# Early expert of a four-layer mixture kernel: weights by GpSimd's queue, two sets of differences on VectorE

### What does this kernel compute?

```python
# conditioning: a residual adapter chosen per batch row, then layer norm with gamma, beta
h = relu(hidden @ w1 + b1);  x = hidden + h @ w2 + b2
normed = (x - mean) * rsqrt(var + eps) * gamma + beta
# mixture: top-p over 8 experts, each 256 -> 1024 -> 256
probs = softmax(x @ Wr + br)
mask = cumsum(sorted_probs) < 0.8;  mask[..., 0] = True
gate = probs * keep
h = relu(einsum('bth,ehf->betf', x, W1) + b1)
y = einsum('betf,efh->beth', h, W2) + b2
out = einsum('bte,beth->bth', gate, y)
```

### What does the change do?

The loads of the early expert's two matrices and its output bias move from SyncE's queue to GpSimd's, behind the same semaphore `s_list`, and count on two other semaphores, so the first matrix can be waited for alone. GpSimd's difference of the first matrix is cut into four instructions, and that of the second one waits for the gates. The low parts of the rows (`DXl`) and of the hidden layer (`DHl`) are made by VectorE: the rows' straight from PSUM ahead of the last `scale`, the hidden layer's eight between the slot order and `columns`. The staging buffer `DST` has six places instead of four, and ScalarE doesn't copy the rows to it any more. TensorE does the rank matmuls before the hidden layer's fifth step instead of its seventh.

```diff
-        DST = XH
+        DST = X[:].rearrange("p t d -> p (t d)")[:, TPC * D:]
...
-        X0_OUT = 1
+        X0_OUT = 4
...
-        DLO = {"w1": 1, "x": 2, "w2": 3, "h": 4, "add": 12}
+        DLO = {"w1": 1, "w2": 2, "add": 3}
...
-            def dense_weights():
-                sp.wait_ge(s_list, 1)
-                e = sp.value_load(DE, min_val=0, max_val=7)
-                sp.dma_start(DR1, t["L0_w1"][bass.ds(e, 1)].rearrange("o p f -> p (o f)")).then_inc(s_cb0, 16)
-                sp.dma_start(DB2, t["L0_ffn_b2"][bass.ds(e, 1), :]).then_inc(s_cb0, 16)
-                for h in range(2):
-                    if h:
-                        sp.wait_ge(s_wg, 3)
-                    sp.dma_start(DR2[h], t["L0_w2"][bass.ds(e, 1)].rearrange("o p f -> p (o f)")[:, h * ND // 2:(h + 1) * ND // 2]
-                                 ).then_inc(s_cb0, 16)
-
-            dense_weights()
...
-            gp.wait_ge(s_cb0, 16 * CB0_IN)
+            gp.wait_ge(s_list, 1)
+            e = gp.value_load(DE, min_val=0, max_val=7)
+            gp.dma_start(DR1, t["L0_w1"][bass.ds(e, 1)].rearrange("o p f -> p (o f)")).then_inc(s_mode, 16)
+            gp.dma_start(DB2, t["L0_ffn_b2"][bass.ds(e, 1), :]).then_inc(s_rrows, 16)
+            for h in range(2):
+                if h:
+                    gp.wait_ge(s_wg, 3)
+                gp.dma_start(DR2[h], t["L0_w2"][bass.ds(e, 1)].rearrange("o p f -> p (o f)")[:, h * ND // 2:(h + 1) * ND // 2]
+                             ).then_inc(s_rrows, 16)
+
             gp.wait_ge(s_dhi, DHI["w1"])
-            gp.tensor_tensor(DW1l, DR1, DW1h.bitcast(F32), ALU.subtract).then_inc(s_dlo, 1)
+            for h in range(4):
+                part = slice(h * ND // 4, (h + 1) * ND // 4)
+                last = gp.tensor_tensor(DW1l[:, part], DR1[:, part], DW1h[:, part].bitcast(F32), ALU.subtract)
+            last.then_inc(s_dlo, 1)
+            gp.wait_ge(s_cb0, 16 * (2 * B + 1))
             for c in range(NC // 2):
                 gamma_beta(c)

-            def dense_lows():
-
-                gp.wait_ge(s_dhi, DHI["x"])
-                gp.tensor_tensor(DXl.rearrange("p k n -> p (k n)"), DST[:, 0:KD * CH],
-                                 DXh.rearrange("p k n -> p (k n)").bitcast(F32), ALU.subtract).then_inc(s_dlo, 1)
+            def dense_w2():
+
+                gp.wait_ge(s_gate, 1)
                 for h in range(2):
                     part = slice(h * ND // 2, (h + 1) * ND // 2)
                     last = gp.tensor_tensor(DW2l[:, part], DR2[h], DW2h[:, part].bitcast(F32), ALU.subtract)
                 last.then_inc(s_dlo, 1)
-                for f in range(8):
-                    gp.wait_ge(s_dhi, DHI["h"] + f)
-                    gp.tensor_tensor(DHl[:, f, :], DST[:, f % 4 * CH:(f % 4 + 1) * CH], DHh[:, f, :].bitcast(F32),
-                                     ALU.subtract).then_inc(s_dlo, 1)
...
             def dense_hidden(f):              # TensorE
                 if f == 0:
-                    pe.wait_ge(s_dlo, DLO["x"])
+                    pe.wait_ge(s_dlo, DLO["w1"])
+                    pe.wait_ge(s_xr, XLO["x"])
...
                 for f in range(8):            # dense_out on TensorE
-                    pe.wait_ge(s_dlo, DLO["h"] + f)
+                    if f == 0:
+                        pe.wait_ge(s_dlo, DLO["w2"])
+                    pe.wait_ge(s_xr, XLO["h"] + f)
...
-                if f == 6:
+                if f == 4:
                     ranks0()
...
             def dense_x():                    # ScalarE
                 act.wait_ge(s_dps, DPS["x"])
-                act.wait_ge(s_out, 16 * (NC - 1))
                 for k in range(KD):
-                    act.activation(DST[:, k * CH:(k + 1) * CH], PS[:, 4 + k, :], ACT.Copy)
                     last = act.activation(DXh[:, k, :], PS[:, 4 + k, :], ACT.Copy)
...
             def dense_hidden(f):              # ScalarE
...
-                if f >= 4:
-                    act.wait_ge(s_dlo, DLO["h"] + f - 4)
+                if f >= 6:
+                    act.wait_ge(s_xr, XLO["h"] + f - 6)
...
-            act.wait_ge(s_cb0, 16 * CB0_IN)
+            act.wait_ge(s_mode, 16 * 2)
             act.activation(DW1h, DR1, ACT.Copy).then_inc(s_dhi, 1)
...
+            act.wait_ge(s_rrows, 16 * 3)
             for h in range(2):
                 last = act.activation(DW2h[:, h * ND // 2:(h + 1) * ND // 2], DR2[h], ACT.Copy)
...
+                dense_lows()                  # VectorE, in order0
                 dve.wait_ge(s_out, 16 * (NC - 1))
                 dve.wait_ge(s_dlo, DLO["w2"])
                 link(columns(0))
...
+            def dense_lows():
+
+                for f in range(8):
+                    dve.wait_ge(s_dhi, DHI["h"] + f)
+                    lo(DHl[:, f, :], DST[:, f % 6 * CH:(f % 6 + 1) * CH], DHh[:, f, :]).then_inc(s_xr, 1)
+                dve.wait_ge(s_xr, XR0)
...
             ln(3)
+            dve.wait_ge(s_dhi, DHI["x"])
+            lo(DXl, PS[:, 4:4 + KD, :], DXh).then_inc(s_xr, 1)
             scale(3)
```

More of the change, by code:

```diff
@@ L295, in build @@
         N_SMALL = 12
-        CB0_IN = 2 * B + 5
         s_cb0 = sem("gamma_beta_in")
@@ L332, in build @@
         s_sc_sb = sem("score_row")
-        s_xr = sem("pool_rhs")
+        s_xr = sem("dense_low_or_pool_rhs")
+        XLO = {"x": 1, "h": 2}
+        XR0 = 9
         s_parg, s_phigh, s_plow = sem("pool_args"), sem("pool_high"), sem("pool_low")
@@ L760, in dense_add @@
                 gp.dma_start(XD[0:B * SEQ].rearrange("(t p) d -> p t d", p=P)[:, 0:TPC, :], X[:, 0:TPC, :]).then_inc(s_rrows, 16)
-            dense_lows()
+            dense_w2()
             dense_add()
@@ L1374, in _ @@
             pe.wait_ge(s_sc_sb, B)
-            pe.wait_ge(s_xr, 1 + NC + 1)
+            pe.wait_ge(s_xr, XR0 + 1 + NC + 1)
             for b in range(B):
@@ L1693, in dense_hidden @@
                 act.wait_ge(s_dps, DPS["h"] + f)
-                if f == 2:
+                if f == 0:
+                    act.wait_ge(s_out, 16 * (NC - 1))
                     act.wait_ge(s_lgu, NC)
-                if f >= 4:
-                    act.wait_ge(s_dlo, DLO["h"] + f - 4)
+                if f >= 6:
+                    act.wait_ge(s_xr, XLO["h"] + f - 6)
                 ps = PS[:, 4 + (f + 2) % 3, :]
-                act.activation(DST[:, f % 4 * CH:(f % 4 + 1) * CH], ps, ACT.Relu, bias=BBD[:, f:f + 1])
+                act.activation(DST[:, f % 6 * CH:(f % 6 + 1) * CH], ps, ACT.Relu, bias=BBD[:, f:f + 1])
                 act.activation(DHh[:, f, :], ps, ACT.Relu, bias=BBD[:, f:f + 1]).then_inc(s_dhi, 1)
@@ L1717, in _ @@
             e = act.value_load(DE, min_val=0, max_val=7)
+            act.wait_ge(s_cb0, 16 * (2 * B + 1))
             act.activation(BBD, B1[0][:, bass.ds(e * 8, 8)], ACT.Copy)
+            act.wait_ge(s_rrows, 16 * 3)
             for h in range(2):
```

### Where does the old version spend its time?

How to read it: one execution, slowest core, us unless ns; L and a number is a source line. 1 busy time by engine, 2 the same in 40 slices (tenths; PEclk the granted TensorE clock), 3 DMA queues, 4 the chain that set the end, 5 groups by cost and what they waited for, 6 DMA issues and landing times.

```text
span 1169.6 us, 26224 instructions
## 1 busy us (share of the span) xinstructions
PE 1011.1 (86%) x7535; PEld 949.7 (81%) x7536; DVE 912.1 (78%) x1561; ACT 642.7 (55%) x1379; POOL 560.5 (48%) x377
## 2 busy tenths in 40 slices
PE   6676999999999999999959749997968848889896
PEld 5465999999999999999946549997758845778785
DVE  6897888888888898888838778785759855866795
ACT  3624777676767676767525557672557615214221
POOL 1834388887888788888640044542057720000000
PEclk9578999999999999999976869998979969989998
DMA  6416586878787777777631267753277652030202
GB/s 209 147 39 230 185 251 206 252 220 258 210 247 225 251 222 240 232 245 227 162 73 32 70 227 265 256 166 123 90 233 248 214 183 92 14 91 24 96 14 73
DMA packets 82988, 200.09 MB, mean 171 GB/s; under 512 B 16452, under 2 KB 56917, under 8 KB 69749
## 3 DMA queue, kind: packets, MB, share of 16 engines
q1 hardware_dynamic: 59572, 156.73, 40.2%
q0 software_dynamic: 23360, 42.73, 14.7%
HBM read 165.46 MB, written 33.96 MB: 170 GB/s over the span
## 4 chain that ended last, share of the span: by engine, by line
PE 66%; DVE 11%; DMA 8%; issue 7%; ACT 2%; POOL 2%; SPq 1%; POOLq 1%; DVEq 1%; ACTq 0%
PE ps L883 21%; PE ps L884 20%; PE ps L885 20%; DMA y_rows<-w_raw,slot_rows 2%; PE ps L980 2%; DVE hidden_lo L1819 1%; DMA w_raw<-z_rows,slot_rows 1%; PE ps L895 1%; DVE featB_lo L1819 1%; DMA x_rows<-x_tok 1%; POOL w_raw L773 1%; DVE x_tok L2168 1%; DMA x_rows<-w_raw,slot_rows 1%; DMA z_tok<-y_rows 1%; DMA hidden_f<-in_L_w 1%
## 5 line engine op out<-in xcount | busy, mean ns | idle before, releaser
L1543 ACT ACTIVATE hidden_f<-ps,b_block 128x256 f32<-128x256 f32 x456 | 234.5, 514 | 175.3 <-PE ps L885 171.9
L773 POOL DMA_INDIRECT x_tok<-z_gate_rows,slot_rows x82 | 224.6, 2739 | 85.6 <-DVE block_gates L2122 61.4
L1544 ACT ACTIVATE hidden_hi<-ps,b_block 128x256 fp32r<-128x256 f32 x456 | 236.6, 519 | 0.0
L883 PE MATMUL ps<-w_hi,featA_hi 128*128 128x256 f32 (+1 forms) x676 | 195.9, 290 | 14.9 <-DVE scratch L2517 8.3
L883 PE MATMUL ps<-featB_hi,hidden_hi 128*128 128x256 f32 x672 | 192.4, 286 | 3.5 <-DVE hidden_lo L1819 3.5
L884 PE MATMUL ps<-w_lo,featA_hi 128*128 128x256 f32 (+1 forms) x676 | 194.8, 288 | 0.0
L885 PE MATMUL ps<-w_hi,featA_lo 128*128 128x256 f32 (+1 forms) x676 | 194.7, 288 | 0.0
L884 PE MATMUL ps<-featB_lo,hidden_hi 128*128 128x256 f32 x672 | 189.2, 281 | 0.0
L885 PE MATMUL ps<-featB_hi,hidden_lo 128*128 128x256 f32 x672 | 188.6, 281 | 0.0
L1819 DVE TENSOR_TENSOR hidden_lo<-hidden_f,hidden_hi 128x512 fp32r<-128x512 f32 x264 | 170.2, 691 | 15.0 <-ACT hidden_hi L1544 13.6
L801 POOL DMA_INDIRECT x_rows<-w_raw,slot_rows x82 | 136.2, 1661 | 39.1 <-issue 23.8
(11 more groups left out here) (517 smaller groups left out, 2555.5 us busy)
## 6 DMA issues: line engine op xcount, KB each, us to landing
scratch<-in_L_w SPq DMA_DIRECT2D x51, 1024.0 KB, 5.0
z_tok<-in_L_w SPq DMA_DIRECT2D x32, 1024.0 KB, 8.2
x_tok<-in_L_w SPq DMA_DIRECT2D x20, 1024.0 KB, 5.0
b_block<-in_L_ffn_b POOLq DMA_DIRECT2D x63, 128.0 KB, 6.4
scratch<-in_L_w SPq DMA_DIRECT2D x13, 512.0 KB, 4.3
z_tok<-y_rows SPq DMA_DIRECT2D x12, 512.0 KB, 5.5
z_tok<-in_L_w SPq DMA_DIRECT2D x12, 512.0 KB
z_rows<-z_tok SPq DMA_DIRECT2D x8, 512.0 KB, 2.9
```

The source lines that it names most:

```text
L773: gp.indirect_dma_start(XBL[L][:, k, tt, :], None, ZD if L else ZD0, bass.IndirectOffsetOnAxis(ap=TOK[:, q * BTT + tt:q * BTT + tt + 1], a ...
L883: nc.tensor.matmul(out, lh, rh, start=first, stop=False)
L1543: act.activation(HF[:, f // 2, part], ps, func, bias=b1)
L1544: act.activation(HTh[:, k, f // 2, part], ps, func, bias=b1).then_inc(s_hhi[L], 1)
```

### How fast was the old version?

| | |
|---|---|
| median of 3 runs | 1176.29 us (1171.84 to 1176.97) |
| the profiled execution | 1171.33 us, span 1169.6 us |
| busy share | TensorE 86%, VectorE 78%, ScalarE 55%, GpSimd 48% |
| favoured expert's number written (L2554) | 10.96 us |
| SyncE issues the first weight load (L612) | 19.15 us |
| ScalarE done with the chunk transposes before L1710 | 22.9 us |
| GpSimd's difference of the first weights (L733) | 30.51 us, 4.52 us long |
| early expert's hidden layer on TensorE, first matmul | 50.52 us |
| early expert's output layer on TensorE, first matmul | 77.06 us |
| GpSimd's store of the finished chunk, 512 KB (L760) | issued 93.38 us, landed 103.86 us |

### Did it help?

New time over old: 0.9933, so faster.

The kernel after took 1165.77 us (median of nine runs, 1162.88 to 1170.37) against 1174.22 us of the kernel before in as many runs. The ratio is 0.9933, with a 95% interval of 0.9912 to 0.9954, so 0.5 to 0.9% faster. The gain is 8.45 us by the medians and 7.9 us by the ratio. The profiled execution has a span of 1163.2 us.

The account below looks back on a forecast made before the run. Between 20 and 104 us, ScalarE's wait for the early expert's weights and VectorE's router chain stretched by GpSimd bound the kernel; 5 + 4.5 + 6.5 less 1.3 and some 4 give about 11 us: 1165 us, range 1159 to 1172.

Parts of the forecast that it names:

- The first matrix is ready when ScalarE comes free, 5 us off the front: Early expert's front: GpSimd's queue is free, first weights there at 22.9 us; with the difference cut in four, 5 us gained.
- the rival, 1179 us: GpSimd's queue: slow delivery lands the second weights near 53 us, ScalarE stands before them, about 1179 us; chance of slower 0.05.
- Three softmax operations lose 4.5 us, the comparisons 6.5, against 1.3 us for the row difference: VectorE's router chain: about 4.5 and 6.5 us shorter with GpSimd silent; row difference adds about 1.3 us ahead of softmax.
- The gates were forecast near 53 us: End of VectorE's router chain: gates come near 53 us instead of 69.2.
- Row scaling and slot order keep their 13 us, so the output layer starts near 66.5 us: VectorE behind the gates: first hidden difference near 66 us, TensorE's output layer near 66.5 us instead of 77.06.
- some 4 us for the later differences: Eight hidden differences on VectorE, only after row scaling and slot order: some 4 us taken off the gain.
- after waiting 8.1 us for VectorE's first hidden difference, as forecast: TensorE: the output layer, not the hidden layer, then waits for VectorE; first hidden difference near 66 us.
- Slot matmuls and all behind them 11 us earlier: TensorE's slot matmuls, at 90.18 us before, and all behind them shift by about 11 us.
- 1165 us: Whole kernel: predicted time 1165 us, range 1159 to 1172; chance of faster 0.84.

### Why was the prediction right, and what was smaller than forecast?

The main cause of the gain (8.45 us by the medians, 7.9 us by the ratio) is that the early expert is done earlier: its output layer starts at 68.79 us instead of 77.06, and the first block of the remaining tokens 8.9 us earlier. Two steps make it. ScalarE rounds the first weight matrix at 22.69 us instead of 28.45, because it waits for that matrix alone, loaded from an idle queue, and not for all the weights. And GpSimd no longer runs beside VectorE's router chain, whose softmax operations and comparisons shrink by 4.65 and 6.6 us. Neither part gives the whole. With only the loads, the wait and the cut difference changed the kernel took 1170.24 us against 1174.41 before (ratio 0.9963); with the loads, the wait and the first difference put back, and so only the other differences moved, it took 1173.11 us (0.999), which is not told from nothing. Together they gave 0.9933. The larger part alone falls short because it brings the finished rows up against VectorE's run of sixteen one-hots (tables of zeros and ones for the slot matmuls): GpSimd's four additions, 3.24 us before, took 14.94 us, and the store behind them was issued 4 us later than before instead of earlier. Holding the one-hots for the additions brought them to 2.77 us, moved the first block from 107.74 to 104.58 us and gave 0.9941 (0.9914 to 0.9969). That is not told from the whole change by the times; that the moved differences add something to the front with the one-hots held is seen in the trace alone, in a first block at 101.86 us. In the whole change VectorE has its first one-hots done early and waits 3.11 us for TensorE before the third expert's, and the additions take 3.22 us.

Point by point:

- *The first matrix is ready when ScalarE comes free, 5 us off the front.* Right. ScalarE did not wait, and gained 5.8 us; the first hidden matmul gained 6.7. Most of ScalarE's gain is the lone wait: with the loads put back on SyncE's queue and the first matrix still waited for alone, it started at 24.06 us. The cut in four did its part: VectorE's difference that stands beside GpSimd's took 4.03 and 4.01 us in the two kernels with GpSimd's in one piece, and 0.66 to 1.81 us in the five with it cut.
- *GpSimd's queue might deliver slowly (the rival, 1179 us).* It did not. The 1 MB load was issued at 12.62 us and needed 5.6 us to land; ScalarE was not free before 22.69. The second matrix, which the rival had landing near 53 us, was there by 23.3.
- *Three softmax operations lose 4.5 us, the comparisons 6.5, against 1.3 us for the row difference.* Right: 5.52 to 0.87 us, 8.76 to 2.17 us, and 1.19 us. The gates were forecast near 53 us and came at 52.25. The forecast's own terms, 5 + 4.5 + 6.5 less 1.3, give 54.5 and not 53: the front and the row difference together were put at 3.7 us and gave 5.7.
- *Row scaling and slot order keep their 13 us, so the output layer starts near 66.5 us.* This is the step that failed; in the sum it is the term of some 4 us for the later differences. From VectorE's last router step (52.25 us) to the output layer passed 16.54 us instead of 7.86, which is 8.7 us more and not 4. Scaling and slot order took 15.6 us: scaling 10.6 instead of 6.3, as GpSimd's difference of the second matrix runs in its first 4.9 us, and slot order 5.0 instead of 6.6, as GpSimd has no hidden differences there any more. The forecast read scaling's price from a stretch in which GpSimd was all but idle, and did not ask what it would do beside it. With that difference moved ahead of the softmax, scaling's first four instructions took 1.67 us again instead of 5.95; but a softmax operation then took 2.72 us instead of 0.29, and the kernel took 1165.81 us, the same as without that move. The output layer started at 68.79 us, after waiting 8.1 us for VectorE's first hidden difference, as forecast.
- *Slot matmuls and all behind them 11 us earlier.* They came 7.5 us earlier. Of the missing 3.5 us 2.3 are the late start of the output layer. Some 0.8 us more is TensorE: from the output layer's start to the slot matmuls it took 13.87 us instead of 13.12. The last 0.4 us lie in the forecast, whose output layer was only 10.6 us earlier. On TensorE the clock differs: after an idle 8.1 us its granted clock stood at the lower level, 1.2 GHz, from 68.8 to 73.8 us (matmuls of 0.42 us), and then at 2.4 GHz (0.28 us); before, the lower level lasted from 78 to 81 us. The busy time of TensorE in three stretches of the kernel after, with the granted clock (PEclk) as a share of 2.4 GHz behind it, and then in one stretch of the kernel before:

```profile
core 0: us, PE busy (x), PEclk, DMA share, GB/s
60.70:68.80 8.10, 0.01 (x1) 0.69 0.52 138
68.80:73.80 5.00, 5.00 (x23) 0.50 0.02 5
73.80:82.00 8.20, 8.20 (x71) 0.99 0.00 0
```

```profile
78.00:81.00 3.00, 3.00 (x16) 0.50 0.46 69
```

- *1165 us.* Measured 1165.77, though the gain was 8.45 us and not 11.3: the kernel before, run more often, has a median of 1174.22 us and not 1176.29. That the figure is met within 0.8 us is therefore luck: the forecast gain taken from 1174.22 us would have given 1162.9.

On the blocked scaling the Trainium skill has the rule, on its page SBUF — State Buffer, in the section "SBUF: two separate sides": VectorE and GpSimd share a pair of ports under an exclusive lock, which a VectorE instruction with two SBUF inputs takes against a GpSimd instruction that reads SBUF, and the loser blocks for the whole instruction. The trace agrees: of the four first scaling instructions, each with two SBUF inputs, two took 2.61 and 2.62 us beside GpSimd's 2.40 and 2.58 us, and the others 0.47.

What stays open: the time between the store's issue and the first block is 17.4 us before and 16.0 after, and most of it is the landing of the store, 10.5 and 9.1 us; no run tells what set that. Nor does a run change the earlier rank matmuls or the larger staging buffer by themselves.

### What carries over to other kernels?

When two loads share a wait, look which of them the first user needs; waiting for that one alone was worth 4.4 us of the 5.8 us at ScalarE here, and the choice of queue 1.4. Work taken off one engine has to be placed beside an instruction of the other that does not collide with it, and the price of the neighbour must be read with that work running. A lead is kept only if nothing behind it collides anew: look at which instructions the earlier work will now stand beside.

### What did the runs show of the hardware?

The blocking is not even-handed. Between GpSimd's instructions of 2.4 us VectorE got one instruction in, but not between GpSimd's four scaling instructions of 0.7 us, beside which one VectorE operation took 2.72 us (0.29 without them). The other way round, one GpSimd addition of 0.7 us waited 12.89 us through sixteen one-hots of 0.6 us and the two operations behind them.

GpSimd's store of 512 KB took 8.9 to 10.6 us to land in the six kernels that issued it while VectorE's one-hots ran, and 3.4 us in the one that issued it after them (only the loads, the wait and the cut difference changed). The block weights were loaded in those same stretches, and no run here separates the two.
